# First pass of a graph kernel: row norms, feed-forward input and second-table rows moved from VectorE to ScalarE, hand-overs one or two steps longer, and a reload issued from another queue

## The diff under test

In the first pass the normed rows for the features, the input of the feed-forward and the rows of the second table are written by ACT (activations with a scale and a bias per row) in place of DVE's tensor_scalar; DVE only computes the biases. Mean and variance of the two layer norms come from three dependent activations (sum, sum of squares, root) on ACT in place of bn_stats and bn_aggr on DVE. The lags of these stages, counted in steps, are longer, as is the spacing of the ranks' stages. `mean` now holds the negative mean, so the second pass adds it. Between the passes the seven copies that reload x and the loads of two weights are issued from ACT's queue, no longer from SyncE's. The remaining edits (semaphores merged, arrays declared, a wait moved) are left out here.

```diff
@@ -50,6 +50,7 @@
 XR = 3
 THIRDS = 3
 HALF = -(-NB // 2)
+WEIGHTS = 3 + 32 + 8 + 3
 TC4 = 12
 ENOUGH = ((2, 7.0), (5, 16.0), (8, 24.0))
 MOST = 16.0
@@ -612,9 +618,9 @@
             sp.dma_start(dst_n[0:NP - 1, PER:PER + 1], dst.rearrange("(p e) -> p e", e=PER)[1:NP, 0:1],
                          allow_slow_non_contiguous=True).then_inc(s_dst, 16)
             sp.dma_start(src_n, src.rearrange("(p e) -> p e", e=PER)).then_inc(s_src, 16)
-            sp.dma_start(rel_sb[0:RP, :, 0:D], rel.rearrange("(k p) d -> p k d", k=RK)).then_inc(s_gw, 16)
-            sp.dma_start(gw[:, 0:D], gate_w.broadcast_to([P, D])).then_inc(s_gw, 16)
-            sp.dma_start(gb[:, :], gate_b.rearrange("(o d) -> o d", o=1).broadcast_to([P, 1])).then_inc(s_gw, 16)
+            sp.dma_start(rel_sb[0:RP, :, 0:D], rel.rearrange("(k p) d -> p k d", k=RK)).then_inc(s_w, 16)
+            sp.dma_start(gw[:, 0:D], gate_w.broadcast_to([P, D])).then_inc(s_w, 16)
+            sp.dma_start(gb[:, :], gate_b.rearrange("(o d) -> o d", o=1).broadcast_to([P, 1])).then_inc(s_w, 16)
             sp.dma_start(X[:, 0:NB - 1, :], x[0:(NB - 1) * P, :].rearrange("(b p) d -> p b d", p=P)).then_inc(s_x, 16)
             sp.dma_start(X[0:TAIL, NB - 1, :], x[(NB - 1) * P:N, :]).then_inc(s_x, 16)
 
@@ -751,7 +757,7 @@
                     load_old0(b + 1)
                 if RB <= b < NB and b % RB == 0:
                     store_types(b // RB - 1)
-                for c in {NB - 1: (0, 1), NB: (2, 3), NB + 1: (4, 5), NB + 2: (6,)}.get(b, ()):
+                for c in {NB - 1: (0, 1), NB: (2, 3), NB + 1: (4, 5, 6)}.get(b, ()):
                     load_pair(c)
             store_types(RANKS - 1)
             stored_rows()
@@ -764,11 +770,6 @@
             load_old1(0)
             load_types(0)
             load_types(1)
-            for c in range(NB // 7):
-                sp.dma_start(X[:, 7 * c:7 * c + 7, :],
-                             x1_d.rearrange("(b p) d -> p b d", p=P)[:, 7 * c:7 * c + 7, :]).then_inc(s_xl, 16)
-            sp.dma_start(f1, w1.rearrange("(t p) n -> p t n", p=P)).then_inc(s_fw, 16)
-            sp.dma_start(f2, w2.rearrange("(t p) n -> p t n", p=P)).then_inc(s_fw, 16)
             for n in range(2, NB * SPB):
                 if n % SPB == SPB - 1 and n // SPB + 1 < NB:
                     load_old1(n // SPB + 1)
@@ -1002,7 +1003,7 @@
                 for i in range(RB):
                     rank_ones(i)
                     rank_tri(i)
-                for t in range(STEPS + 50):
+                for t in range(STEPS + 54):
                     b, w = t // WINS, t % WINS
                     if t < STEPS:
                         histogram(t)
@@ -1014,17 +1015,17 @@
                         move(b, w // 5)
                     for r in range(1, RANKS):
                         for i in range(blocks_of(r)):
-                            if t == CYCLE * (r - 1) + 20 + 6 * i:
+                            if t == CYCLE * (r - 1) + 20 + 8 * i:
                                 rank_ones(RB * r + i)
-                            if t == CYCLE * (r - 1) + 22 + 6 * i:
+                            if t == CYCLE * (r - 1) + 24 + 8 * i:
                                 rank_tri(RB * r + i)
-                    for m in at(t, 49):
+                    for m in at(t, 51):
                         feed_forward(m)
-                    for m in at(t, 46):
+                    for m in at(t, 48):
                         turn_ffn(m)
-                    for m in at(t, 37):
+                    for m in at(t, 39):
                         messages(m)
-                    for m in at(t, 35):
+                    for m in at(t, 36):
                         turn_features(m)
                     for r in at3(t, CYCLE + 6):
                         if r < RANKS - 1:
@@ -1378,13 +1379,14 @@
                 act.wait_ge(s_tp, 2)
                 floated(0)
                 act.wait_ge(s_trow, 28)
-                for t in range(STEPS + 54):
+                act.wait_ge(s_scaled, 2)
+                for t in range(STEPS + 58):
                     b, w = t // WINS, t % WINS
                     if t < STEPS:
                         counts_out(t)
-                    for m in at(t, 47):
+                    for m in at(t, 49):
                         ffn_turned(m)
-                    for m in at(t, 35):
+                    for m in at(t, 36):
                         features_turned(m)
                     for r in at3(t, CYCLE + 6):
                         if r < RANKS - 1:
@@ -1393,12 +1395,18 @@
                         floated(b + 1)
                     if b < NB and w == WINS - 1:
                         places_out(b)
-                    for m in at(t, 52):
-                        deviation2(m)
-                    for m in at(t, 43):
-                        deviation1(m)
-                    for m in at(t, 40):
+                    for m in at(t, 31):
+                        normed(m)
+                    for m in at(t, 42):
                         embed_norm(m)
+                    for m in at(t, 44):
+                        deviation(m, s_var1, s_std1)
+                    for m in at(t, 47):
+                        ffn_input(m)
+                    for m in at(t, 54):
+                        deviation(m, s_var2, s_std2)
+                    for m in at(t, 57):
+                        table_row(m)
                 types_turned(RANKS - 1)
 
             def features_turned(b):
@@ -1414,19 +1422,48 @@
                 act.wait_ge(s_norm, 2 * b + 1)
                 nc.scalar.activation(ssq[:, b:b + 1], ssq[:, b:b + 1], ACT.Sqrt).then_inc(s_norm, 1)
 
-            def deviation1(b):
-                act.wait_ge(s_var1, b + 1)
-                nc.scalar.activation(rstd[:, b:b + 1], rstd[:, b:b + 1], ACT.Sqrt).then_inc(s_std1, 1)
+            def normed(b):
+
+                act.wait_ge(s_xr[b % XR], 16 * (b // XR + 1))
+                if b >= 1:
+                    act.wait_ge(s_feat, b)
+                nc.scalar.activation(xhat, xr[:, b % XR, :], ACT.Identity, scale=rstd[:, b:b + 1],
+                                     bias=less[:, b:b + 1]).then_inc(s_xhat, 1)
+
+            def deviation(b, ready, done):
+
+                act.wait_ge(ready, b + 1)
+                some = 2 * (2 * b + (ready is s_var2)) + 1
+                nc.scalar.activation(junk, xr[:, b % XR, :], ACT.Copy, scale=-1.0 / D,
+                                     accum_out=mean[:, b:b + 1]).then_inc(s_dev, 1)
+                act.wait_ge(s_dev, some)
+                nc.scalar.activation(junk, xr[:, b % XR, :], ACT.Square, bias=mean[:, b:b + 1],
+                                     accum_out=sm1[:, b:b + 1]).then_inc(s_dev, 1)
+                act.wait_ge(s_dev, some + 1)
+                nc.scalar.activation(rstd[:, b:b + 1], sm1[:, b:b + 1], ACT.Sqrt, scale=1.0 / D, bias=eps[:, :]).then_inc(done, 1)
+
+            def ffn_input(b):
+
+                act.wait_ge(s_shift1, b + 1)
+                if b >= 1:
+                    act.wait_ge(s_ffn_tp, b)
+                nc.scalar.activation(ffn, xr[:, b % XR, :], ACT.Identity, scale=rstd[:, b:b + 1],
+                                     bias=moved_by[:, 0:1]).then_inc(s_ffn, 1)
+
+            def table_row(b):
+
+                act.wait_ge(s_shift2, b + 1)
+                if b >= 2:
+                    act.wait_ge(s_rowd[b % 2], 16 * (b // 2))
+                nc.scalar.copy(row[:, b % 2, D:W], degu[:, b:b + 1].broadcast_to([P, W - D]))
+                nc.scalar.activation(row[:, b % 2, 0:D], xr[:, b % XR, :], ACT.Identity, scale=rdeg[:, b:b + 1],
+                                     bias=moved_by[:, 1:2]).then_inc(s_row, 1)
 
             def ffn_turned(b):
                 act.wait_ge(s_ffn_tp, b + 1)
                 if b >= 1:
                     act.wait_ge(s_fed, b)
                 nc.scalar.copy(ffn_t, psE[:, 2, 0:D]).then_inc(s_ffn_t, 1)
-
-            def deviation2(b):
-                act.wait_ge(s_var2, b + 1)
-                nc.scalar.activation(rstd[:, b:b + 1], rstd[:, b:b + 1], ACT.Sqrt).then_inc(s_std2, 1)
 
             def types_turned(r):
                 w = C * blocks_of(r)
@@ -1489,6 +1526,14 @@
                 act.wait_ge(s_typd[0], 16 * -(-RANKS // 2))
                 act.wait_ge(s_typd[1], 16 * (RANKS // 2))
                 act.wait_ge(s_idx, 1)
+                act.wait_ge(s_split, PAIRS)
+                for k in range(XR):
+                    act.wait_ge(s_x1d[k], 16 * len(range(k, NB, XR)))
+                for c in range(NB // 7):
+                    act.dma_start(X[:, 7 * c:7 * c + 7, :],
+                                  x1_d.rearrange("(b p) d -> p b d", p=P)[:, 7 * c:7 * c + 7, :]).then_inc(s_xl, 16)
+                act.dma_start(f1, w1.rearrange("(t p) n -> p t n", p=P)).then_inc(s_w, 16)
+                act.dma_start(f2, w2.rearrange("(t p) n -> p t n", p=P)).then_inc(s_w, 16)
                 for n in range(SPB, LAST + 26):
                     for m in due2(n, 24):
```

(84 more changed lines are left out.)

## The program it belongs to

```python
x = x + gnn0(layernorm(x), W1, W2, b, src, dst)
x = x + layernorm(x) @ weight.T + bias
x = x + gnn1(layernorm(x), src, dst, edge_type, relation_emb, msg_w, upd_w, gate_w, ...)
x = x + routed_ffn(layernorm(x), wr, w1, w2, ...)

def gnn0(feat, ...):
    t1 = feat @ W1
    msg = (t1[src] + feat[src] * feat[dst] @ W2) / scale[:, None]   # scale from the degrees
    embed = leaky_relu(where(in_cnt > 0, t1 + segment_sum(msg, dst), 0) + b)
    return embed / maximum(norm(embed), 1e-12)

def layernorm(x):
    return (x - mean(x)) / sqrt(var(x) + 1e-5)
```

## Where the time went without the edit

| | |
|---|---|
| median of 3 runs | 4166.44 us (4163.3 to 4168.21) |
| profiled execution | 4169.26 us |
| its span | 4167.5 us |
| PE busy | 3655.8 us (88%) |
| DVE busy | 3018.5 us (72%) |
| ACT busy | 929.6 us (22%) |
| POOL busy | 1647.6 us (40%) |

### One profiled run, no edit

How to read it: one execution, slowest core, us unless ns; L and a number is a source line. 1 busy time by engine, 2 the same in 40 slices (tenths; PEclk the granted TensorE clock), 3 DMA queues, 4 the chain that set the end, 5 groups by cost and what they waited for, 6 DMA issues and landing times.

```text
span 4167.5 us, 75840 instructions
## 1 busy us (share of the span) xinstructions
PE 3655.8 (88%) x25967; PEld 2913.9 (70%) x25967; DVE 3018.5 (72%) x8780; ACT 929.6 (22%) x2252; POOL 1647.6 (40%) x1733
## 2 busy tenths in 40 slices
PE   6829999999999999985799999999999998999985
PEld 6827777777777777773577677677777766777764
DVE  8989999999999899974555566565565555665654
ACT  4053333333333333320011111111111111111111
POOL 1000000000000000005777777777777777777770
PEclk9999999999999999997999999999999999999997
DMA  5210000000000000006555555555555555555542
GB/s 164 51 66 15 19 22 18 20 19 22 20 19 21 20 20 19 22 23 184 136 133 136 136 133 139 134 136 135 135 137 136 133 137 135 134 139 134 137 128 69
DMA packets 226254, 368.22 MB, mean 88 GB/s; under 512 B 67568, under 2 KB 170240, under 8 KB 225876
## 3 DMA queue, kind: packets, MB, share of 16 engines
q0 software_dynamic: 82320, 228.41, 21.8%
q1 hardware_dynamic: 131716, 126.46, 10.9%
q10 hardware_dynamic: 11840, 8.50, 0.7%
HBM read 328.20 MB, written 35.00 MB: 87 GB/s over the span
## 4 chain that ended last, share of the span: by engine, by line
PE 39%; DVE 27%; POOL 18%; issue 9%; DMA 5%; ACT 1%; SPq 1%; DVEq 0%; POOLq 0%; ACTq 0%
POOL arena L809 18%; PE psE L967 11%; PE psE L925 6%; DMA arena<-t_d,srci 4%; PE psE L1185 3%; DVE arena L1700 3%; PE psY L952 2%; DVE arena L1619 2%; DVE X L1725 2%; PE psY L910 2%; PE psT L910 2%; PE psT L952 2%; PE psY L888 2%; DVE relw L1725 2%; PE psE L1049 1%
## 5 line engine op out<-in xcount | busy, mean ns | idle before, releaser
L809 POOL DMA_INDIRECT arena<-t_d,srci x1715 | 1635.4, 954 | 2419.8 <-issue 2365.8
L925 PE MATMUL psE<-arena 128*128 128x257 f32 x3430 | 1062.8, 391 | 101.3 <-DVE arena L1749 98.3
L967 PE MATMUL psE<-arena,X 128*128 128x256 bf16 (+1 forms) x7203 | 919.9, 273 | 0.0
L967 PEld LDWEIGHTS psE<-arena,X 128*128 128x128 bf16 x7203 | 685.5, 98 | 110.9 <-issue 0.5
L925 PEld LDWEIGHTS psE<-arena 128*128 128x128 f32 x3430 | 536.7, 192 | 183.8 <-DVE arena L1749 87.8
L1749 DVE TENSOR_TENSOR arena<-arena,psY 128x257 f32<-128x257 f32 x857 | 350.5, 420 | 431.3 <-DMA arena<-t_d,srci 260.1
L1749 DVE TENSOR_TENSOR arena<-arena,psT 128x257 f32<-128x257 f32 x858 | 350.6, 420 | 425.5 <-DMA arena<-t_d,srci 245.0
L910 PE MATMUL psT<-relw,arena 126*128 126x257 bf16 x2574 | 431.7, 276 | 17.2 <-DVE arena L1740 17.2
L910 PE MATMUL psY<-relw,arena 126*128 126x257 bf16 x2577 | 431.1, 276 | 0.0
L910 PEld LDWEIGHTS psT<-relw,arena 126*128 126x128 bf16 x2574 | 252.3, 98 | 163.4 <-DVE arena L1740 17.9
L1700 DVE TENSOR_SCALAR arena<-iof,dstf 128x128 f32<-128x128 f32 x1715 | 364.0, 297 | 1.9 <-PE psE L925 1.8
(11 more groups left out here) (336 smaller groups left out, 4493.8 us busy)
## 6 DMA issues: line engine op xcount, KB each, us to landing
arena<-types_d SPq DMA_DIRECT2D x245, 220.5 KB
arena<-t_d,srci POOLq DMA_INDIRECT x1715, 2.9
arena<-acc_d SPq DMA_DIRECT2D x98, 130.0 KB
arena<-dst_p SPq DMA_DIRECT2D x784, 1.5 KB
arena<-src_p SPq DMA_DIRECT2D x784, 1.5 KB
acc_d<-arena ACTq DMA_DIRECT2D x1, 6370.0 KB, 22.6
t_d<-arena SPq DMA_DIRECT2D x7, 910.0 KB, 4.2
t_d<-arena SPq DMA_DIRECT2D x49, 130.0 KB, 2.1
```

The costliest lines, as they stand in the source:

```text
L809: pool.indirect_dma_start(gath[:, n % RG, :], None, t2_d, bass.IndirectOffsetOnAxis(ap=srci[:, n:n + 1], axis=0)).then_inc(s_g[n % RG], 16)
L925: ins = nc.tensor.matmul(psE[:, b % 2, 0:DW], sel[:, n // SG % 3, k % SG, :], gath[:, n % RG, 0:DW], start=False, stop=(k == C - 1))
L967: ins = nc.tensor.matmul(bank[:, 0:wide], adj[:, b % 2, s, :], parts_t[:, s, at0:at0 + wide], start=False, stop=(s == NB - 1 and part == 2))
```

## On the chip

The kernel now needs 3.0% less time.

The changed kernel takes 4039.15 us (median of 8 runs, 4037.08 to 4040.38) against 4165.9 us for the kernel before (8 runs, 4161.24 to 4169.44). The ratio is 0.9696, with a 95% interval of 0.9685 to 0.9706: 127 us faster. The profiled execution of the changed kernel has a span of 4035.2 us, 132.3 us less than the 4167.5 of before. That is 5.5 us more than the medians differ, because the profiled execution of before (4169.26 us) was 3 us slower than its median and that of the changed kernel (4036.96 us) 2 us faster; which stretch holds these 5 us is not known.

A forecast was written before the change was run, and what follows sets the result against it. PE and DVE, both nearly full, bound the first pass and POOL's gather calls the second. 4166 - 70 (PE's idle) + 3 (serial end) - 20 (seam) = 4079, rounded to 4078 us; range 4035 to 4125 us.

The forecast's parts named there:

- how much of PE's idle goes: First pass: two thirds to four fifths of PE's 2.2 us idle a block goes, 65 to 80 us, taken as 70.
- The seam: Between the passes: with the reload off SyncE's queue, POOL starts earlier and keeps that gain, 20 us less.
- The tail of the pass: Serial end of the first pass: sum, squares and root follow one another on ACT, perhaps 3 us more.
- ACT's share: First pass: ACT takes on some 3.3 us a block and stays below half full.
- The way to a slower kernel: First pass: ACT waits at new operations and delays count copies, 2 us a block more, 4180 us; chance of slower 0.04.

## Looking back

### Why the prediction held, and where its sizes were off

**Main cause.** In the first pass the kernel before left PE idle for 70 us in every 1,000, waiting for DVE. In the changed kernel PE is busy 499.89 of 500 us. The stretch of the histograms (PE's counts of the edges), from the first to the last, shrank from 1529.9 to 1426.3 us, 103.6 of the 132.3 us by which the traced executions differ. With the reload of x and the two weights put back on SyncE's queue, so that only the first pass was changed, the kernel took 4060.18 us, 106 us less than the 4165.9 before.

**Both halves of the first pass's change are needed.** The prediction said that taking about 2.8 us a block from DVE and asking for its results a step or two later would remove PE's waits, without a price for either alone. (DVE's busy time fell from 29.1 to 26.5 us a block, about 2.5 us.) Five kernels price them (us):

| | old lags | long lags |
|---|---|---|
| work on DVE, reload on SyncE | 4165.9 | 4115.0 |
| work on ACT, reload on ACT | 4106.7 | 4039.2 |
| work on ACT, reload on SyncE | not run | 4060.2 |

The long lags alone gave 51 us: then DVE was busy 939 of 1,000 us, and PE still idled 32. The moved work alone gave 38 us (59 less the 21 of the reload's queue): DVE then waited 101.4 us for PE, yet PE idled 44. Together they gave 106, 17 more than the two added. With DVE time alone given back to the changed kernel (six unused statistics passes a block) it took 4110.8 us, 72 more, so DVE's load costs time with the long lags as well. The traces of these kernels, cut at the same events, say the same (us):

| stretch | before | long lags alone | moved work alone, reload on ACT | all but the reload | changed |
|---|---|---|---|---|---|
| histograms, first to last | 1529.9 | 1479.3 | 1495.1 | 1426.2 | 1426.3 |
| last histogram to first gather | 54.6 | 57.2 | 54.4 | 57.2 | 57.4 |
| gathers, first to last | 2180.7 | 2180.1 | 2157.4 | 2176.8 | 2155.1 |
| last gather to the end | 100.5 | 97.1 | 96.7 | 94.9 | 95.3 |

**The term that was mis-sized: how much of PE's idle goes.** The prediction took two thirds to four fifths of 2.2 us a block and so 70 us, and gave no reason for the fraction. All of it went, and the term was 104 us: the changed kernel shows next to no wait of PE between 500 and 1500 us, and the full 2.2 us a block, which the prediction had read from the trace, make 103 us over its 47 blocks. The total of 127 us against 88 predicted put the time 4 us above the lower edge of the range, 4035 us, so the range held only just. The sum 4166 - 70 + 3 - 20 is 4079 and not the 4078 stated; that changes nothing.

**Which of the lags matters.** With only the ranks' stages (the products, running totals and places that sort the edges by type) spaced as before, the changed kernel took 4091.6 us, 52 more, of the 68 that all lags are worth together. With one step less at the feed-forward input it took 4042.9, only 4 more. A wait in the trace is not its price: with all old lags and the work on ACT PE waited 26.2 us in 1,000 at the feed-forward input and 2.4 at the ranks, and yet the ranks cost 52 us and the feed-forward step 4. The timelines give the reason for the feed-forward wait. PE waited there only for one block in three, in the kernel before and with all old lags alike, when a rank's place stage (1.8 us of DVE) stood directly ahead of that hand-over in DVE's order. It was the ranks' spacing that put it there: with the ranks alone spaced as before, PE waited 21.6 us at the ranks and again 10.9 at the feed-forward input, whose own lags were untouched. The wait at the ranks has to do with DVE's order too: with the old spacing two of three scans stand behind one-hots of the sorting, and with the new none does. That with all old lags it was only 2.4 us may be because PE's other waits let DVE get ahead (the scans of a group then began 1.9, 2.7 and 3.5 us after their product, against 3.2, 3.1 and 5.4 with the ranks alone put back); that was not tested. Nor was how the 52 us divide between distance and position, and 11 of the 68 us (67.6 less 52.5 and 3.7) are not assigned to a lag.

**The seam was nearly right.** At the seam, the stretch between the two passes, SyncE issued the reload ahead of the third load of edge types, which DVE needs for POOL's gathers to go on; 20 us were forecast for moving the reload to ACT's queue. With it put back the kernel took 21.0 us more, and DVE's wait for types was 29.5 us again (29.9 before). SyncE had spent 25.5 us issuing the reload before it issued that load. The bytes are the same and the DMA engines are as full: between 1800 and 1820 us their busy share is 1.07, and it was 1.08 before (1900 to 1920 us); types still arrived earlier. The Trainium skill says on its page DMA: Bandwidth & Descriptors, section Issuing engines are not separate DMA queues, that DMAs started from different engines run on the same DMA engines, and that starting them from several only saves the time a sequencer needs to start them, which it calls usually small beside the DMA itself. The trace of before agrees: the nine issues took 2.8 us each, against 15.4 us from issue to landing of a copy of x. But the nine together were 25.5 us for the load behind them. That all of the 21 us is issue time is argued, for the reload also moved to another DMA queue. The gathers' stretch differs by 25.6 us between the two kernels, and the queue accounts for 21.7; no run assigns the rest.

**The tail of the pass: the right number from the wrong cause.** 3 us more were forecast for the serial end, since sum, squares and root follow one another on ACT. The stretch from the last histogram to the first gather did grow, from 54.6 to 57.4 us. But with the long lags alone, where DVE still computes the statistics, it was 57.2 us, and with the work on ACT at the old lags 54.4. The longer lags lengthen the end; the serial activations added nothing that shows. That the term came out was luck. The stretch after the last gather shrank by 5.2 us; it is shorter by 3.4 to 5.6 us in each of the other three kernels too, and no cause is given.

**ACT's share was underestimated, without effect.** 3.3 us a block were expected from the sizes of DVE's passes. ACT's busy time rose from 160 to 238 of 500 us at blocks of about 32 and 29.5 us, so from 10.2 to 14.0 us a block: 3.8 us. The same row pass of 128x256 that took DVE 408 to 413 ns takes ACT 597 to 612 ns.

**The way to a slower kernel did not come.** It was that ACT, in order, waits at its new stages and delays its copies of the counts, which PE needs; its 4180 us did not follow from its own 2 us a block over 47 blocks, which with 4078 us give 4172. In the changed kernel PE waited for these copies 1.4 us in the whole pass (1.8 before). The mechanism does exist: with DVE loaded again PE waited 24.2 us in 1,000 for them.

### What to carry to other kernels

When two engines are both nearly full, look at each wait between them for both its sides: how loaded the producer is, and how many steps lie between question and answer. Relief of the one without the other gave 38 and 51 us here, both together 106. Look also at what stands ahead of the answer in the producer's own order: with the ranks spaced as before, a 0.73 us scan began 2.8 us late behind other work. Do not price a hand-over by its own wait in the trace; look in the timeline at what stood ahead of it each time, and put that back. Here a wait at one hand-over was made by the spacing of another stage. A bulk load issued ahead of a small urgent one can delay it although the DMA engines are as full either way; moving it to an idle engine's queue gave 21 us.

### What the runs showed of the hardware

An activation's time depends on where scale and bias come from. Groups of ACT in the changed kernel, 500 to 1500 us:

```profile
L1440 ACT ACTIVATE arena<-arena,mean 128x256 f32<-128x256 f32 x68 | 34.6, 509 | 2.2
L1437 ACT ACTIVATE arena<-arena 128x256 f32<-128x256 f32 x68 | 28.4, 418 | 55.0 <-DVE arena L1981 32.6 <-DVE arena L1994 21.3
L1430 ACT ACTIVATE arena<-arena,less,rstd 128x256 f32<-128x256 f32 x34 | 20.8, 612 | 0.0
...
L1450 ACT ACTIVATE arena<-arena,moved_by,rstd 128x256 f32<-128x256 f32 x34 | 20.3, 597 | 0.1
L1443 ACT ACTIVATE rstd<-sm,eps 128x1 f32<-128x1 f32 x68 | 20.0, 295 | 2.2
```

The same 128x256 takes 418 ns with a constant scale, 509 with a bias per row, 597 to 612 with both per row: 88 to 103 ns for each (the functions differ as well: Copy, Square and Identity). The Trainium skill gives this on its page ScalarE: Activation LUTs, section What ACT_TABLE_LOAD costs: 186 ns plus 0.833 ns an element, and about 93 ns for each pointer operand. An estimate from these figures is 399, 492 and 585 ns for 256 elements. The trace agrees within 27 ns, always above. The root of one column costs 295 ns with a bias operand, where before it was 204 ns without.

The granted clock that a trace reports can be at odds with its own durations. For the first 300 us it reads 1.00 (the 2.4 GHz level) in the trace of before and 0.57 in that after, 0.50 (the 1.2 GHz level) from 40 to 100 us. Yet PE does the same work in the same time: 182.90 and 182.94 us busy for 1,813 matmuls each, and the 125x49 matmuls take 269 ns on average in both. The histogram's matmuls between 300 and 310 us, where the readings are 1.00 and 0.59 (least, median and greatest ns; the line before first):

```profile
L952 PE MATMUL psT<-relw x3: 327/447/528, 308.3 to 308.8; 128*128 128x392 bf16 x1, 128*128 128x294 bf16 x1, 128*128 128x147 bf16 x1
```

```profile
L953 PE MATMUL psT<-relw x3: 327/448/528, 307.6 to 308.2; 128*128 128x392 bf16 x1, 128*128 128x294 bf16 x1, 128*128 128x147 bf16 x1
```

From 325 to 400 us, where both traces read 1.00, the same three shapes take 231, 294 and at most 341 ns in both. So both kernels ran these matmuls equally slowly, and it is the reading of 1.00 in the trace of before that does not fit. The lower mean of the whole span after (0.951 against 0.979) is therefore no loss of the change. Why the readings differ is not known.
